# Attention groups every fourth projection unit, projections kept in pairs by VectorE, scores taken out by ScalarE and masked by GpSimd

## The chip, the core and the metric

One core of a Trainium2 chip runs the whole kernel. Its engines are TensorE (PE in the profile, its weight loads PEld), VectorE (DVE), ScalarE (ACT), GpSimd (POOL) and SyncE (SP), which issues most DMAs. Each engine works through its own list of instructions in order, and waits on semaphores that others raise. The metric is the time of one execution on the device in microseconds, the median of several runs.

## What is computed

`x` and `ctx` are 4 x 1024 tokens of 1024 numbers. A gated cross attention is followed by a gated feed-forward layer with shared and routed experts. The change lies in the attention. In it every token attends only within itself: its 16 heads are the sequence.

```python
Q = (layernorm(x) @ Wq.T + bq).reshape(bs, sl, H, HD)      # H = 16, HD = 64
K = (ctx @ Wk.T + bk).reshape(bs, sl, H, HD)
V = (ctx @ Wv.T + bv).reshape(bs, sl, H, HD)
score = jnp.einsum('bshd,bsgd->bshg', Q, K)                # 16 x 16 for each token
weight = softmax(score)
attn = jnp.einsum('bshg,bsgd->bshd', weight, V)
x = x + jnp.tanh(g_xattn[0]) * (attn @ Wo.T + bo)
...                                                        # then the experts, untouched here
```

## The kernel before, in words

Four phases follow one another: the values V, the attention, the output projection with the routing of tokens, and the experts. Matrices are held as pairs of 16-bit floats (`_hi` and `_lo`, the rounded number and the rest), and a product is three matmuls.

The attention runs over 16 blocks (`NBLK`) of 256 tokens. Blocks 0, 1 and 12 to 15 are written out, blocks 2 to 11 are a hardware loop of five turns with two blocks each. Within a block every engine's program is a loop over 16 slots n. In slot n TensorE computes projection unit n: `project`, 24 matmuls over 256 tokens for two heads, units 0 to 7 of Q from `xt`, units 8 to 15 of K from `ct`, into one of four PSUM banks `proj_ps`. A unit's result is scaled, given its bias and kept in `whole` by ScalarE (its even head, two instructions) and VectorE (its odd head, two), then split: `qk_hi` by ScalarE, `qk_lo` by GpSimd.

While block b is projected, the attention of block a = b - 1 runs in four groups i = 0 to 3 of 64 tokens. A group is a chain through four engines:

1. `scores` on TensorE, 24 matmuls into `score_ps`. Four 32x32 squares on the diagonal of each are of use.
2. VectorE adds the mask to the four squares (`sc<-score_ps,mask`) and takes the maximum (`neg_max`).
3. GpSimd `lower`: adds the negative maximum. ScalarE: exponential. VectorE: sums and reciprocals (`inverses`). GpSimd `divide`.
4. VectorE transposes (`sc_t`), ScalarE makes `probs_hi` (in `probs_t`), VectorE `probs_lo`, four instructions each.
5. `weigh` on TensorE, 24 matmuls with the values into `attn_ps`; ScalarE `keep_attn` copies it out and SyncE stores it.

The table `PAIR = [1, 4, 7, 10]` gives the slot of each group's scores, and the lags `SUMMED`, `TURNED`, `SPLIT` and `WEIGHED` say how many slots later each step stands. So the fourth group is weighted in slot 15, and no chain crosses into the next block. In the same slots stands the preparation of the next block: the load of x, its statistics, norm and split (`X_AT`), its transposes by DMA, the split of the context at a block's start (`ct`: ScalarE, then GpSimd), and the load of the values. Blocks 12 to 14 also split early weights of the next phase (`job`, slots 3 and 9), and block 15 the weights `wo`. The last block's own attention (`LAST`) is woven into the first steps of the routing phase.

## Time and profile before

| what | us |
|---|---|
| median of 3 runs | 3148.74 (3146.95 to 3151.18) |
| the profiled execution | 3141.79 |
| its span, first to last instruction | 3139.9 |
| blocks 1 to 11 | 654.4 |
| blocks 12 to 14 | 191.3 |
| block 15 up to the first output projection | 68.9 |

The profile shows one execution on the core. TensorE is busy for 93% of the span, but its matmuls overlap, so a busy TensorE need not be at its pace; the distance from one unit's first matmul to the next one's is what counts. VectorE is busy for 72%, GpSimd 60%, ScalarE 48%. The attention phase lies between 330 and 1290 us.

### The profile page before, as it was taken

Reading aid. Unit: us, or ns where it says so; the run is one execution under the profiler, and the core shown is the slowest. Engines: PE = TensorE matmul, PEld = TensorE weight load, DVE = VectorE, ACT = ScalarE, POOL = GpSimd, SP = SyncE. Lnnn points to the kernel's source line nnn. Section 1 sums busy time; section 2 is a strip of 40 time slices with the busy share of each in tenths; the row PEclk is TensorE's granted clock in tenths of the full one; section 3 lists DMA queues with packets and bytes.
Section 4 is the critical chain, followed back from the end, with each engine's and each line's share of the span. In section 5 each row is a group of like instructions: output and inputs, shape, how many; then the busy total and the mean of one; then the engine's idle time right before and its main releaser. Section 6 shows DMA issues by size and latency. Waiting matters only on the chain.

```text
span 3139.9 us, 79388 instructions
## 1 busy us (share of the span) xinstructions
PE 2927.1 (93%) x29440; PEld 1792.8 (57%) x29440; DVE 2268.0 (72%) x3543; ACT 1496.3 (48%) x2548; POOL 1881.4 (60%) x1664
## 2 busy tenths in 40 slices
PE   6999987988888888799999999999999999999997
PEld 2444776777777677456666646444444444444443
DVE  7877577777677667678888786777767777777774
ACT  4443456556556655421111112555555555555553
POOL 6677545545545444345555565677677777777774
PEclk8999999999999999899999999999999999999999
DMA  4552433423333342454444454889999999999996
GB/s 144 169 177 94 122 79 86 108 72 85 103 81 81 103 117 73 130 143 139 139 138 135 135 142 162 228 238 258 269 247 246 270 254 259 266 266 271 268 277 137
DMA packets 391296, 526.73 MB, mean 168 GB/s; under 512 B 238846, under 2 KB 286974, under 8 KB 382928
## 3 DMA queue, kind: packets, MB, share of 16 engines
q1 hardware_dynamic: 311248, 322.75, 33.3%
q0 software_dynamic: 79872, 201.48, 27.2%
q8 instruction: 129, 2.11, 0.3%
q14 instruction: 47, 0.39, 0.0%
HBM read 356.00 MB, written 201.79 MB: 178 GB/s over the span
## 4 chain that ended last, share of the span: by engine, by line
PE 68%; DVE 12%; issue 10%; ACT 4%; POOL 4%; DMA 1%; SPq 0%; POOLq 0%; ACTq 0%; DVEq 0%
PE eturn_ps L2368 5%; PE v_ps L2379 4%; PE g_ps L2379 4%; PE v_ps L2381 4%; PE v_ps L2380 4%; PE edown_ps L2396 4%; PE edown_ps L2397 4%; PE edown_ps L2398 4%; PE g_ps L2381 3%; PE g_ps L2380 3%; DVE probs_t L1036 3%; PE v_ps L509 3%; PE v_ps L511 3%; PE v_ps L510 3%; DVE sc L1008 3%
## 5 line engine op out<-in xcount | busy, mean ns | idle before, releaser
L2150 POOL DMA_INDIRECT out<-outs,target x252 | 399.3, 1585 | 217.2 <-ACT outs L2247 160.1
L814 POOL TENSOR_TENSOR qk_lo<-whole,qk_hi 128x256 f16<-128x256 f32 x256 | 285.9, 1117 | 333.3 <-ACT qk_hi L895 327.4
L2117 POOL DMA_INDIRECT rows<-rows_dram,index x256 | 391.8, 1530 | 118.7 <-POOL index L2113 60.1
L2269 DVE TENSOR_TENSOR ext_lo<-eturn_ps,ext_hi 128x1024 f16<-128x1024 f32 x254 | 310.5, 1222 | 200.3 <-ACT ext_hi L2204 200.3
L2204 ACT ACTIVATE ext_hi<-eturn_ps 128x1024 f16<-128x1024 f32 x254 | 260.0, 1024 | 145.7 <-PE eturn_ps L2368 145.4
L1098 PE MATMUL proj_ps<-xt,wq_wo_hi 128*128 128x256 f16 x1024 | 286.6, 280 | 18.0 <-issue 16.9
L1098 PE MATMUL proj_ps<-ct,wk_hi 128*128 128x256 f16 x1024 | 288.7, 282 | 0.0
L1099 PE MATMUL proj_ps<-ct,wk_hi 128*128 128x256 f16 x1024 | 287.9, 281 | 0.0
L1099 PE MATMUL proj_ps<-xt,wq_wo_hi 128*128 128x256 f16 x1024 | 285.9, 279 | 1.9 <-issue 1.9
L1100 PE MATMUL proj_ps<-ct,wk_lo 128*128 128x256 f16 x1024 | 287.3, 281 | 0.0
L1100 PE MATMUL proj_ps<-xt,wq_wo_lo 128*128 128x256 f16 x1024 | 285.5, 279 | 0.0
L2247 ACT ACTIVATE outs<-edown_ps,weight 128x512 f32<-128x512 f32 x252 | 173.2, 688 | 226.6 <-PE edown_ps L2398 224.0
L994 DVE TENSOR_SCALAR whole<-proj_ps,bias 64x128 f32<-64x128 f32 x512 | 182.4, 356 | 134.7 <-PE proj_ps L1100 124.6
L1462 POOL DMA_INDIRECT table_dram<-record,entry x192 | 231.0, 1203 | 75.7 <-issue 49.0
L2341 DVE TENSOR_SCALAR outs<-edown_ps,weight 128x512 f32<-128x512 f32 x252 | 189.1, 750 | 104.4 <-PE edown_ps L2398 103.5
L884 ACT ACTIVATE whole<-proj_ps,bias 64x128 f32<-64x128 f32 x512 | 183.1, 358 | 94.4 <-PE proj_ps L1100 89.6
L2264 DVE SCALAR_TENSOR_TENSOR ew_lo<-ew_in,ew_hi 128x2048 f16<-128x2048 f32 (+1 forms) x128 | 223.6, 1747 | 0.4 <-ACT ew_hi L2191 0.4
L1850 PE MATMUL o_ps<-wq_wo_hi,at_hi 128*128 128x512 f16 x512 | 195.9, 383 | 12.4 <-DVE wq_wo_lo L1000 8.3
L1036 DVE TENSOR_TENSOR probs_t<-sc_t,probs_t 32x256 f16<-32x256 f32 x256 | 177.8, 695 | 35.0 <-ACT probs_t L906 31.9
L509 PE MATMUL v_ps<-vw_hi,xo_hi 128*128 128x512 f16 x448 | 172.8, 386 | 29.1 <-DVE vw_lo L416 28.7
L2396 PE MATMUL edown_ps<-ew_hi,h_hi 128*128 128x512 f16 x512 | 194.1, 379 | 2.2 <-DVE h_lo L2282 2.2
L1852 PE MATMUL o_ps<-wq_wo_hi,at_lo 128*128 128x512 f16 x512 | 195.6, 382 | 0.0
(229 smaller groups left out, 8086.7 us busy)
## 6 DMA issues: line engine op xcount, KB each, us to landing
ew_in<-w_up SPq DMA_DIRECT2D x64, 1024.0 KB
ew_in<-w_down SPq DMA_DIRECT2D x64, 512.0 KB
c_in<-ctx_t SPq DMA_DIRECT2D x23, 1024.0 KB, 7.2
v_dram<-vt SPq DMA_DIRECT2D x64, 256.0 KB, 2.3
x_in<-x SPq DMA_DIRECT2D x16, 1024.0 KB, 5.4
values<-v_dram SPq DMA_DIRECT2D x32, 512.0 KB, 8.0
attn_dram<-attn SPq DMA_DIRECT2D x64, 256.0 KB, 2.0
a_in<-attn_dram SPq DMA_DIRECT2D x32, 512.0 KB, 4.2
```

The costliest lines, as they stand in the source:

```text
L509: pe.matmul(out, ch, wh, start=(k == 0), stop=False)
L814: pool.tensor_tensor(part_of_qk(1, b, n), whole_chunk(n), part_of_qk(0, b, n), ALU.subtract).then_inc(qk_lo_made, 1)
L1036: last = dve.tensor_tensor(here[:, 1], square(sc_t, k)[:, i % 2], here[:, 0], ALU.subtract)
L1098: pe.matmul(out, wh, mine[:, 0, k, :], start=(k == 0), stop=False)
L1099: pe.matmul(out, wh, mine[:, 1, k, :], start=False, stop=False)
L1100: last = pe.matmul(out, wl, mine[:, 0, k, :], start=False, stop=(k == KC - 1))
L2117: pool.indirect_dma_start(out=rows[par][:, k, :], out_offset=None, in_=rows_dram, in_offset=bass.IndirectOffsetOnAxis(ap=index[:, par, k:k ...
L2150: pool.indirect_dma_start(out=out, out_offset=bass.IndirectOffsetOnAxis(ap=target[:, k:k + 1], axis=0), in_=outs_of(e)[:, k, :], in_offset ...
L2204: act.activation(by_half(xt_hi, e, k), turned_ps(e, k).rearrange("p h k t -> p k h t"), ACT.Copy).then_inc(xt_hi_made, 1)
L2269: dve.tensor_tensor(by_half(xt_lo, e, k), turned_ps(e, k).rearrange("p h k t -> p k h t"), by_half(xt_hi, e, k), ALU.subtract).then_inc(xt ...
L2379: pe.matmul(out, wh, xt_hi[par][:, c, :], start=(c == 0), stop=False)
L2396: pe.matmul(to, hh, w_hi[:, par, cols], start=True, stop=False)
```

## The change

The groups' scores stand in slots 1, 5, 9 and 13, four slots apart, and the later steps of the fourth group run on into the block after (`due` now returns pairs of block and group, for block b - 1 and for block b - 2). In the last block they stand three slots apart, and what would lie behind slot 15 is done in it. Two projection units share a PSUM bank, and VectorE alone keeps them as a pair, by four instructions that multiply, and add the bias as a broadcast tensor; the halves `qk_hi` and `qk_lo` are made for a pair at a time, in odd slots. `whole` holds two pairs. ScalarE copies the scores' squares out of PSUM (`extract`), GpSimd adds the mask for all of them (`mask_scores`), and VectorE only takes the maximum. The statistics of both x tiles stand in slot 3. The values are loaded in slot 3, behind the store of the old fourth group. The last block's attention in the routing phase gets the same steps.

```diff
-WHOLE = 4
+WHOLE = 2
-PAIR = [1, 4, 7, 10]
-SUMMED, TURNED, SPLIT, WEIGHED = 1, 2, 3, 5
-KEPT_AT = [7, 10, 13, 15]
+PAIRS = UNITS // 2
+MAXED, SUMMED, TURNED, SPLIT, WEIGHED, KEPT = 1, 2, 3, 4, 5, 6
-X_AT = {"stats": (2, 3), "norm": (5, 6), "hi": (7, 10), "lo": (8, 11), "turn": (9, 12)}
+X_AT = {"stats": (3, 3), "norm": (6, 7), "hi": (7, 10), "lo": (8, 11), "turn": (9, 12)}
...
+def due(b, n, lag):
+    found = []
+    if b.register is not None or b.base >= 2:
+        found += [(b.plus(-2), i) for i in range(NP) if 1 + 4 * i + lag - UNITS == n]
+    if b.register is not None or b.base >= 1:
+        apart = 3 if is_last(b) else 4
+        for i in range(NP):
+            at = 1 + apart * i + lag
+            if (min(at, UNITS - 1) if is_last(b) else at) == n:
+                found.append((b.plus(-1), i))
+    return found
...
     def bank(n):
-        return proj_ps[n % BANKS][:, 0:BLK]
+        return proj_ps[n // 2 % BANKS][:, n % 2 * BLK:(n % 2 + 1) * BLK]
...
# SyncE
-            if attend:
-                for half in range(2):
-                    load_values(b.plus(-1), half)
...
+                for a, i in due(b, n, KEPT):
+                    store(a, i)
+                if n == KEPT + 1 + 3 * 4 - UNITS and not is_static(b, 0):
+                    for half in range(2):
+                        load_values(b.plus(-1), half)
...
# GpSimd
+        def mask_scores(a, i):
+            pool.wait_ge(extracted, a.times(NP, i + 1))
+            pool.tensor_tensor(sc[:, i % 2], sc[:, i % 2], mask[:].unsqueeze(1).broadcast_to([P, GROUPS, SQ]),
+                               ALU.add).then_inc(masked, 1)
...
# ScalarE
+        def extract(a, i):
+            act.wait_ge(scored, a.times(2 * NP, 2 * (i + 1)))
+            act.wait_ge(probs_turned, a.times(NP, i - 1))
+            for k in range(P // SQ):
+                last = act.activation(square(sc, k)[:, i % 2], square(score_ps, k)[:, :, k * SQ:(k + 1) * SQ], ACT.Copy)
+            last.then_inc(extracted, 1)
...
# VectorE
+        def keep(b, m):
+            dve.wait_ge(projected, b.times(UNITS, 2 * m + 2))
+            dve.wait_ge(qk_lo_made, b.times(PAIRS, m + 1 - WHOLE))
+            for odd in range(2):
+                rows = slice(odd * HD, (odd + 1) * HD)
+                for half in range(2):
+                    last = dve.scalar_tensor_tensor(
+                        kept(m, half, odd), bank_of_pair(m, half, odd), 1.0 / SCALE,
+                        bias[rows, 2 * m:2 * m + 2].unsqueeze(2).broadcast_to([HD, 2, P]), ALU.mult, ALU.add)
+            last.then_inc(qk_kept, 1)
...
# TensorE
-            pe.wait_ge(even_kept, freed(b, n))
-            pe.wait_ge(odd_kept, freed(b, n))
+            if n % 2 == 0:
+                pe.wait_ge(qk_kept, b.times(PAIRS, n // 2 - BANKS + 1))
...
-                if attend:
-                    for i in due(n, WEIGHED):
-                        weigh(b.plus(-1), i)
-                    for i in due(n, 0):
-                        scores(b.plus(-1), i)
+                for a, i in due(b, n, WEIGHED):
+                    weigh(a, i)
+                for a, i in due(b, n, 0):
+                    scores(a, i)
```

VectorE's order from the start of block 12, before (`whole` is a kept projection, `sc` the scores, `neg_max` their maximum, `sums` and `rsums` the sums and their inverses, `stats` and `moments` the next block's statistics, `up_lo` an early weight):

```order
L994 TENSOR_SCALAR whole<-proj_ps,bias 64x128 x4
L1008 TENSOR_TENSOR sc<-score_ps,mask 32x256 x4
L1014 TENSOR_REDUCE neg_max<-sc 128x8
L994 TENSOR_SCALAR whole<-proj_ps,bias 64x128 x2
L1019 TENSOR_REDUCE sums<-sc 128x8
L1023 RECIPROCAL rsums<-sums 128x8
L969 BN_STATS stats<-x_in 128x6 x2
L975 BN_AGGR moments<-stats 128x2
L994 TENSOR_SCALAR whole<-proj_ps,bias 64x128 x2
L1029 STREAM_TRANSPOSE sc_t<-sc 128x256
L1714 SCALAR_TENSOR_TENSOR up_lo<-early_stage,up_hi 128x1024
```

and after:

```order
L1037 STREAM_TRANSPOSE sc_t<-sc 128x256
L1044 TENSOR_TENSOR probs_t<-sc_t,probs_t 32x8x32 x4
L1022 TENSOR_REDUCE neg_max<-sc 128x8
L1008 SCALAR_TENSOR_TENSOR whole<-proj_ps,bias 64x2x128 x4
L1027 TENSOR_REDUCE sums<-sc 128x8
L1031 RECIPROCAL rsums<-sums 128x8
L1729 SCALAR_TENSOR_TENSOR up_lo<-early_stage,up_hi 128x1024
L981 BN_STATS stats<-x_in 128x6 x2
L987 BN_AGGR moments<-stats 128x2
L981 BN_STATS stats<-x_in 128x6 x2
L987 BN_AGGR moments<-stats 128x2
L1037 STREAM_TRANSPOSE sc_t<-sc 128x256
```

The old fourth group's transposition and `probs_lo` now stand first, the mask's four instructions are gone, a pair's keep stands between group 0's maximum and its sums, and the job and both tiles' statistics stand between its sums and its transposition.

GpSimd's order from the same place, before (`ct` is the context's split, `veps` and `rstd` a tile's deviation; the last row is group 0's division, the adds of `neg_max` its `lower`):

```order
L793 TENSOR_TENSOR ct<-c_in,ct 128x2048
L814 TENSOR_TENSOR qk_lo<-whole,qk_hi 128x128x2
L799 TENSOR_TENSOR sc<-sc,neg_max 128x256
L814 TENSOR_TENSOR qk_lo<-whole,qk_hi 128x128x2
L784 TENSOR_SCALAR veps<-moments 128x1
L789 TENSOR_TENSOR rstd<-veps,power 128x1
L807 TENSOR_TENSOR sc<-sc,rsums 128x256
```

and after:

```order
L801 TENSOR_TENSOR ct<-c_in,ct 128x2048
L807 TENSOR_TENSOR sc<-sc,mask 128x256
L814 TENSOR_TENSOR sc<-sc,neg_max 128x256
L829 TENSOR_TENSOR qk_lo<-whole,qk_hi 128x128x4
L792 TENSOR_SCALAR veps<-moments 128x1
L797 TENSOR_TENSOR rstd<-veps,power 128x1
L792 TENSOR_SCALAR veps<-moments 128x1
L797 TENSOR_TENSOR rstd<-veps,power 128x1
L822 TENSOR_TENSOR sc<-sc,rsums 128x256
```

Group 0's mask now stands behind the context's split, and its division behind the pair's `qk_lo` and both tiles' deviations, where it stood behind one tile's.

SyncE's order from the same place, before:

```order
L692 DMA x_in<-x 128x2x1024
L722 DMA values<-v_dram 128x16x128 x2
L712 DMA c_in<-ctx_t 128x8x256
L1374 DMA early_stage<-w_shared_up 128x2x512 x2
L730 DMA attn_dram<-attn 128x512
```

and after:

```order
L701 DMA x_in<-x 128x2x1024
L721 DMA c_in<-ctx_t 128x8x256
L1381 DMA early_stage<-w_shared_up 128x2x512 x2
L739 DMA attn_dram<-attn 128x512
L731 DMA values<-v_dram 128x16x128 x2
```

The values' loads moved behind the context's load, the early weights and the store of the old fourth group.

## Rows read from the trace of the kernel before

**Rows 1.** Busy time by stretch: length, each engine (instructions), granted clock, DMA share, GB/s.

```profile
330.90:372.80 41.90, 41.89 (x384) 37.56 (x385) 17.76 (x40) 19.82 (x47) 21.28 (x20) 1.00 0.45 120
372.80:1027.20 654.40, 567.89 (x6338) 480.19 (x6336) 476.51 (x991) 388.94 (x953) 324.60 (x319) 0.95 0.34 87
1027.20:1218.50 191.30, 158.67 (x1733) 133.43 (x1730) 133.29 (x276) 111.13 (x267) 88.01 (x87) 0.93 0.38 96
1218.50:1287.40 68.90, 52.14 (x578) 44.29 (x576) 46.27 (x92) 47.44 (x105) 32.67 (x29) 0.88 0.45 142
653.30:656.70 3.40, 3.40 (x18) 2.47 (x17) 2.75 (x8) 1.89 (x6) 1.27 (x2) 0.51 0.15 55
667.00:673.80 6.80, 5.07 (x24) 3.63 (x25) 0.00 (x0) 3.07 (x5) 5.14 (x3) 0.50 0.60 196
```

**Rows 2.** TensorE's waits, blocks 1 to 11: total, times, longest.

```profile
PE attn_ps L1133 <- DVE probs_t L1036: 67.7, 37, 3.4
PE proj_ps L1098 <- issue: 16.9, 4, 5.4
```

**Rows 3.** TensorE's timeline: start, length, instruction, idle before and releaser.

```profile
640.10 0.86 PE L1133 MATMUL attn_ps<-probs_t,values 128*64 128x128 f16 x24 [1.96 <-DVE probs_t L1036]
...
640.89 0.28 PE L1098 MATMUL proj_ps<-ct,wk_hi 128*128 128x256 f16 x1
...
643.62 0.23 PE L1116 MATMUL score_ps<-qk_hi 64*128 64x128 f16 x2
...
644.40 0.28 PE L1098 MATMUL proj_ps<-ct,wk_hi 128*128 128x256 f16 x1
...
652.11 0.86 PE L1133 MATMUL attn_ps<-probs_t,values 128*64 128x128 f16 x24 [2.30 <-DVE probs_t L1036]
...
668.73 0.37 PE L1098 MATMUL proj_ps<-xt,wq_wo_hi 128*128 128x256 f16 x1 [3.73 <-issue]
```

**Rows 4.** Groups by line and shape, blocks 1 to 11: busy, mean ns, idle before.

```profile
L814 POOL TENSOR_TENSOR qk_lo<-whole,qk_hi 128x256 f16<-128x256 f32 x176 | 198.4, 1128 | 231.1 <-ACT qk_hi L895 226.2 <-DVE rsums L1023 1.3
...
L994 DVE TENSOR_SCALAR whole<-proj_ps,bias 64x128 f32<-64x128 f32 x353 | 125.7, 356 | 91.2 <-PE proj_ps L1100 84.0
...
L895 ACT ACTIVATE qk_hi<-whole 128x256 f16<-128x256 f32 x176 | 82.9, 472 | 3.2
...
L1008 DVE TENSOR_TENSOR sc<-score_ps,mask 32x256 f32<-32x256 f32 x176 | 74.0, 420 | 3.7
...
L918 ACT ACTIVATE attn<-attn_ps 64x256 f32<-64x256 f32 x172 | 64.4, 374 | 1.5
...
L793 POOL TENSOR_TENSOR ct<-c_in,ct 128x2048 f16<-128x2048 f32 x11 | 44.7, 4067 | 7.0 <-ACT ct L860 7.0
...
L969 DVE BATCH_NORM_STATS2 stats<-x_in 128x6 f32<-128x512 f32 x44 | 27.6, 668 | 0.0
...
L799 POOL TENSOR_TENSOR sc<-sc,neg_max 128x256 f32<-128x256 f32 x44 | 27.1, 616 | 77.3 <-DVE neg_max L1014 77.3
...
L860 ACT ACTIVATE ct<-c_in 128x2048 f16<-128x2048 f32 x11 | 20.8, 1893 | 0.0
...
L1014 DVE TENSOR_REDUCE neg_max<-sc 128x8 f32<-128x256 f32 x44 | 18.5, 420 | 1.5
```


**Rows 5.** Line 1738: duration min/median/max in ns, first and last start, shapes.

```profile
L1738 DVE SCALAR_TENSOR_TENSOR gated<-up_ps,gsig x32: 393/425/426, 1337.9 to 1941.9; 128x256 f32<-128x256 f32 x32
```

**Rows 6.** VectorE's timeline: `probs_lo` of two groups.

```profile
660.97 3.12 DVE L1036 TENSOR_TENSOR probs_t<-sc_t,probs_t 32x256 f16<-32x256 f32 x4 [1.00 <-ACT probs_t L906]
...
1276.00 1.75 DVE L1036 TENSOR_TENSOR probs_t<-sc_t,probs_t 32x256 f16<-32x256 f32 x4
```

**Rows 7.** Line 722, the values' loads.

```profile
DMA to landing us min/median/max: 4.7/8.0/9.6
```

**Rows 8.** Block 12: timelines of ScalarE and TensorE.

```profile
1046.10 1.06 ACT L1552 ACTIVATE up_hi<-early_stage 128x1024 f16<-128x1024 f32 x1 [0.89 <-DMA early_stage<-w_shared_up]
...
1053.31 1.49 PE L1133 MATMUL attn_ps<-probs_t,values 128*64 128x128 f16 x24 [5.80 <-DVE probs_t L1036]
```

More of the change, by code:

```diff
@@ L96, with is_last @@
 X_SPLIT = (14, 15)
-def due(n, lag):
-    return [i for i, s in enumerate(PAIR) if s + lag == n]
-def freed(b, j):
-    if j >= BANKS:
-        return b.times(UNITS, j - BANKS + 1)
-    last = max(i for i in range(UNITS) if i % BANKS == j)
-    return b.times(UNITS, last + 1 - UNITS)
+def is_last(b):
+    return b.register is None and b.base == NBLK - 1
+def due(b, n, lag):
[9 more added lines that the diff above has]
+    return found
 def tile_at(job, n):
-    slots = X_AT[job]
-    return [slots.index(n)] if n in slots else []
+    return [t for t, slot in enumerate(X_AT[job]) if slot == n]
 def jobs_at(b, n):
@@ L761, in step @@
                         turn(b.plus(1), t)
-                if attend:
-                    for i in [KEPT_AT.index(n)] if n in KEPT_AT else []:
-                        store(b.plus(-1), i)
+                for a, i in due(b, n, KEPT):
[3 more added lines that the diff above has]
+                        load_values(b.plus(-1), half)
                 if n == 0:
@@ L822, in ahead, with step @@
                 split_ctx(Step(0))
-        def step(b, attend, more):
+        def step(b, more):
             if is_static(b, 0):
+                pool.wait_ge(mask_made, 1)
                 pool.wait_ge(projected, 1)
@@ L930, in ahead, with step @@
                 split_x(Step(0), X_SPLIT.index(i))
-        def step(b, attend, more):
-            if is_static(b, 0):
-                act.wait_ge(bias_landed, 16)
-            else:
+        def step(b, more):
+            if not is_static(b, 0):
                 split_ctx(b)
             for n in range(UNITS):
-                keep(b, n)
-                if attend:
-                    for i in due(n, TURNED):
-                        if is_static(b, 1) and i == 0:
-                            act.wait_ge(probs_zeroed, 1)
-                        split_probs(b.plus(-1), i)
-                    for i in due(n, SUMMED):
-                        exps(b.plus(-1), i)
-                if n >= 1:
-                    split_qk(b, n - 1)
-                if attend and n in KEPT_AT:
-                    keep_attn(b.plus(-1), KEPT_AT.index(n))
+                for a, i in due(b, n, TURNED):
+                    if is_static(b, 1) and i == 0:
+                        act.wait_ge(probs_zeroed, 1)
+                    split_probs(a, i)
+                for a, i in due(b, n, SUMMED):
+                    exps(a, i)
+                if n % 2 == 1 and n >= 3:
+                    split_qk(b, (n - 3) // 2)
+                for a, i in due(b, n, KEPT):
+                    keep_attn(a, i)
                 if not more and 0 <= n - WO_SPLIT < KC:
@@ L986, in split_x @@
                               ).then_inc(x_lo_made, 1)
-        def keep(b, n):
-            dve.wait_ge(projected, b.times(UNITS, n + 1))
-            dve.wait_ge(qk_lo_made, b.times(QKC, n + 1 - WHOLE))
-            for half in range(2):
-                last = dve.tensor_scalar(kept(n, half, 1), bank(n)[HD:P, half * P:(half + 1) * P],
-                                         1.0 / SCALE, bias[HD:P, n:n + 1], ALU.mult, ALU.add)
-            last.then_inc(odd_kept, 1)
+        def keep(b, m):
[8 more added lines that the diff above has]
+            last.then_inc(qk_kept, 1)
         def split_wo(m):
@@ L1003, in maxima @@
         def maxima(a, i):
-            dve.wait_ge(scored, a.times(2 * NP, 2 * (i + 1)))
-            dve.wait_ge(probs_turned, a.times(NP, i - 1))
-            for k in range(P // SQ):
-                last = dve.tensor_tensor(square(sc, k)[:, i % 2], square(score_ps, k)[:, :, k * SQ:(k + 1) * SQ],
-                                         square(mask, k).unsqueeze(1).broadcast_to([SQ, GROUPS, SQ]), ALU.add)
-            last.then_inc(extracted, 1)
-            dve.wait_ge(extracted, a.times(NP, i + 1))
+            dve.wait_ge(masked, a.times(NP, i + 1))
             dve.wait_ge(lowered, a.times(NP, i - 1))
@@ L1045, in ahead, with step @@
                 split_x(Step(0), X_SPLIT.index(i))
[L1047 removed]
+        def step(b, more):
             if is_static(b, 0):
                 dve.wait_ge(bias_landed, 16)
[L1050 removed]
             for n in range(UNITS):
[L1052 to L1061 removed]
+                for a, i in due(b, n, MAXED):
+                    maxima(a, i)
+                for a, i in due(b, n, SUMMED):
+                    inverses(a, i)
+                for a, i in due(b, n, TURNED):
+                    turn_probs(a, i)
+                for a, i in due(b, n, SPLIT):
+                    split_probs(a, i)
+                if n % 2 == 0 and n >= 2:
+                    keep(b, n // 2 - 1)
                 if not more and 0 <= n - WO_SPLIT < KC:
@@ L1074, in step @@
                         split_x(b.plus(1), t)
+            keep(b, PAIRS - 1)
         value[3](dve, ahead)
@@ L1500, in first @@
         def first():
+            mask_scores(LAST, 0)
             lower(LAST, 0)
```

116 lines of the change are left out of this document (53 added, 63 removed).

## The prediction, made before the changed kernel was run

> **What bounds the kernel now.** I read the stretches first: where is time lost against TensorE's own pace? In block 0 there is no attention and TensorE never waits: 16 projection units take 41.9 us, 2.62 us each [rows 1]. A group of score matmuls moves the next unit back by 0.78 us (643.62 to 644.40), a group of weighting matmuls by 0.79 us (640.10 to 640.89) [rows 3]; the unit ahead of a score group takes 2.73 (640.89 to 643.62), some 0.09 lost. A block with four groups of both therefore has a floor of 41.9 + 4 x (0.78 + 0.79 + 0.09) = 48.5 us. Blocks 1 to 11 take 654.4 us, 59.5 each [rows 1]: 11.0 us above the floor. Three parts explain it. Weighting waits for `probs_lo`, the last step of the softmax chain: 67.7 us in the eleven blocks, 6.2 a block. The loop turns, where the first projection waits for nothing that the profile names: 16.9 us in four turns, 1.5 a block [rows 2], 3.73 of them at 668.73 [rows 3]. And the granted clock, 0.95 on average: 3.0 us a block; at a loop turn it is 0.50 for 6.8 us [rows 1]. 6.2 + 1.5 + 3.0 = 10.7.
>
> The timeline shows two of the waits, 1.96 and 2.30 us: the groups stand three units (3 x 2.62 + 0.78 + 0.79 = 9.4 us) apart on TensorE but come 12.0 us apart (640.10, 652.11) [rows 3]. VectorE is busy 476.5 of the 654.4 us, GpSimd 324.6, ScalarE 388.9 [rows 1]; none is full. So it is the latency of one group's chain through four engines in a fixed order that binds, and the question is whether the new order has room for it.
>
> **Prices of the change, per block.**
> *Projections.* 32 copies of VectorE at 0.356 us and as many of ScalarE go; VectorE gets 8 pairs of four 64x256 instructions from PSUM. The trace has no such instruction with a broadcast bias. Bounds: 0.356 (64x128 from PSUM [rows 4]) and 0.85 (double the next row). Nearest is a `scalar_tensor_tensor` from PSUM over 256 elements with a plain second operand, 0.425 us [rows 5]. I take it, 0.435 with the gap: 1.74 us a pair, 13.9 a block, where VectorE's half was 11.4. Hidden: a pair's bank is wanted again only eight units later.
> *Scores out, mask.* VectorE loses 16 x 0.420 = 6.7 us [rows 4]. ScalarE copies the four squares: nearest its 64x256 copy from PSUM, 0.374, so 1.5 us a group. GpSimd adds the mask: the add of the maximum has that shape, 0.616 us [rows 4], plus about 0.2 for GpSimd to take up work. The hop makes a group's chain about 0.7 us longer (1.5 + 0.2 + 0.6 against 1.7).
> The trace has GpSimd's add at 0.616 where VectorE passes over 128x256 once in 0.420 [rows 4]: 1.47 times as long. The Trainium skill (GPSIMD Engine Reference, section Elementwise — side-by-side cycle accounting) puts a two-input add on GpSimd at 1.96 times VectorE's, and speaks against such a move; by it the mask would take 0.82 us (an estimate), 0.2 more a group, and the gain below would shrink by up to 9 us. The row is of this very shape, so I keep 0.616.
> *Halves of Q and K.* `qk_hi` goes from 16 x 0.472 to 8 wider ones: 128x2048 takes 1.893, so at most 0.9 ns an element, 0.47 + 0.21 = 0.68 us at 0.8. `qk_lo` on GpSimd: 1.128 on average for 256 elements; bounds for 512 elements 1.2 (twice 0.616) and 2.3 (twice 1.128) [rows 4]. I take 1.9, because the strided read stays.
> VectorE ends near 43.3 - 11.4 - 6.7 + 13.9 = 39 us a block, ScalarE at 35.4 - 11.4 + 6.0 - 2.1 = 28, GpSimd at 29.5 - 18.0 + 15.2 + 2.5 = 29: all below 48.5. So TensorE stays the pace, unless a chain is late.
>
> **The chain in the new order.** A group now has five units from scores to weighting (about 15.3 us), the next starts four units later, and the fourth group is weighted in slot 2 of the block after next. I lay the prices end to end through the orders shown, with T = 0 at the end of a block's last unit, 0.2 us from the last matmul to its reader and 0.2 more wherever GpSimd takes up work. VectorE's passes over 1024 elements of x I take at 1.3, twice the 0.668 of a statistic's 512 [rows 4].
> Crossing the border: keep of the last pair 0.2 to 1.9, its `qk_hi` 2.7, its `qk_lo` 4.7: the first scores want it at 5.3, so no wait (0.6 to spare). ScalarE: split of the context 1.9 us to 4.6, `probs_hi` of the old group 3, four at some 0.4, to 6.3; then VectorE's `probs_lo`, four instructions that take 1.75 us alone and 3.12 beside GpSimd [rows 6]. GpSimd is at its 4.07 us context step, so about 3: ready at 9.4. Weighting wants it at 8.7: wait 0.8.
> Group 0: scores done 6.2, ScalarE's copy 7.8; the mask waits for GpSimd's context step until 9.2; maximum 10.3; then keep of pair 0, and the sums at 12.7. Now both tiles' statistics (4 x 0.668 and two small ones) stand ahead in slot 3, and GpSimd has the pair's `qk_lo` and both deviations ahead of its division: division 17.9, transposition 18.3, keep of pair 1 20.1, `probs_lo` about 23. Weighting wants it at 21.5: wait about 1.6.
> Group 1: scores done 19.1; ScalarE is at group 0's `probs_hi` and a `qk_hi` until 20.8, copies until 22.4; mask behind a `qk_lo` 23.6, maximum 24.1; keep and a norm, sums 27.7; a `qk_lo`, division 29.4; transposition and keep 31.6, x's rest 32.9, `probs_lo` 35.9. Weighting wants it at 35.3: wait 0.6. Group 2, in the same way from 32.9: copy 34.4, mask 35.6, maximum 36.4, sums 39.4, x's rest 40.7, division 42.6, keep 44.8, `probs_lo` 47.6, wanted at 48.0: no wait.
> Sum 0.8 + 1.6 + 0.6 = 3.0 us a block. In the four blocks after a loop turn TensorE itself comes 6 us later, so half of that is covered there: 2.5 on average against 6.2.
> The value loads are now issued in slot 3, behind the store of the old group 3, near T = 15 and no longer at the block's start; both landings last 4.7 to 9.6 us [rows 7]. Alone I put them at 7, T = 22, just ahead of group 0's probabilities. At 9.6 they would be last by 1.5 us.
> The loop turns stay at 1.5 us. Clock: it was at half from 653.3 to 656.7, after the wait of 2.30 us at 652.11 [rows 1, 3]. With shorter waits I keep the loop turns (TensorE busy 5.07 us of the 6.8 at half speed, 2.5 lost, 4 turns in 11 blocks: 0.9) and 0.6 for others.
> New block: 48.5 + 2.5 + 1.5 + 1.5 = 54.0. Gain 5.5 x 11 = **60 us**.
>
> **Blocks 12 to 14** (63.8 each [rows 1]) also split early weights. ScalarE sits at its job of slot 3 until the weights land, 1046.10 in block 12, 18.9 us after its start, and weighting then waits 5.80 us [rows 8]. Now that job stands ahead of group 0's `probs_hi`, the statistics and the division: 18.9 + 1.1 (ScalarE) + 1.3 (VectorE) + 3.3 + 7 = 31 against 21.5: a wait of 9.5, 3.7 worse. The other waits of these blocks shrink to about 1 and a fall stays: 61.2 each. Gain **8 us**.
> **Block 15** up to the first output projection takes 68.9 us [rows 1]; there groups still come every third unit, and waits of about 1.7, 1.8 and 5 remain; ScalarE and VectorE have some 10 us less work ahead of the last weight split: gain **4 us**. The last block's attention in the routing part gains an extra hop and loses VectorE's four instructions: 0, within 3 either way. All else is untouched.
> Sum: 72 us. The profiled execution took 3141.79 us (span 3139.9 and 1.9 around it): 3070. The median of the runs is 3148.74, 0.2% higher, which gives 3077. I predict 3074, between them.
>
> **Rivals.**
> *A. The wait moves to group 0* (15%): statistics, GpSimd and late values add up to over 4 us there and the clock falls behind it each time. Lost: 4.5 - 1.6 in waits and 1.7 (3.4 us at half speed [rows 1]) in 14 blocks: 64 us back, **3138** as its far end, 3106 half way. For it: slot 3 packs everything. Against: no single price need be high but several.
> *B. TensorE never waits* (15%): contention is less than reckoned. 2.5 + 0.6 us more in 11 blocks: **3040**.
> *C. The paired keep is dear* (6%; slower). It stands three times in group 0's chain and twice in each other. From 0.425 us an instruction to 0.70, a pair costs 1.1 us more, group 0 is 3.3 us later and each other 2.2, 9.9 in all; some half of it adds up, since a late TensorE also brings later scores: 5 us a block, about the whole gain, so 0.70 is the point from which it decides. At 0.85, 1.7 a pair, half of 15.3 is 7.7, 2.2 above the gain: 3148.7 + 11 x 2.2 = **3173**. For it: a broadcast operand, not in the trace. Against: both rows from PSUM follow the element count.
> *D. `qk_lo` is cheaper* (4%). Row: 1.128 us for 256 strided elements [rows 4], part of it perhaps fixed. It stands ahead of each division; at 1.3 each wait is about 0.3 shorter, 1 us a block: **3060**. The Trainium skill (GPSIMD Engine Reference, section Performance pitfalls for Q7 kernels) has about 2.9 cycles an element for strided reads on GpSimd, 1.24 us for 512 at its 1.2 GHz (an estimate): by it this rival would hold. The row, 1.128 for half as many, is nearly as long already, so the trace disagrees and it stays a rival.
>
> **How the numbers follow.** My forecast has 60%, 3055 to 3095 by itself: `qk_lo` from 1.2 to 2.3 is 1 us a block either way, late values up to 1.5. Range 3036 to 3112, which leaves out C, the farther half of A and what of B lies below it, some 18%. This measurement tells about 0.2% (6 us) from no change. Faster: the forecast, A, B and D, less a little for A's far end growing, 0.92; same 0.03 and slower 0.05 from C on either side of its point.
>
> **What the new profile would show.** Right: proj_ps units 2.62 us apart without gaps in a row of four; waits for `probs_lo` near 2.5 a block, longest at the first weighting of a new block's groups; the 64x256 keep at 0.42 to 0.45; granted clock above 0.96 in blocks 1 to 11, falls only at loop turns; a wait of 9 us in blocks 12 and 13. Wrong: weighting waits on a DMA (values), keep over 0.6, scores waiting for `qk_lo` at slot 1, or VectorE without idle time.

## The result, and the profile after

The changed kernel takes 3070.6 us (median of 4 runs, 3068.7 to 3074.3) against 3147.8 for the kernel before: a ratio of 0.9758, 95% interval 0.9741 to 0.9774. The prediction was 3074. The total came close partly by luck: errors cancelled, and block 15's gain had the wrong sign.

In the profiled executions the span went from 3139.9 to 3068.7 us. By stretch (columns as in [rows 1]; blocks 1 to 11, blocks 12 to 14, block 15 up to its first output projection):

```profile
373.60:964.90 591.30, 550.89 (x6315) 470.76 (x6314) 417.70 (x809) 356.02 (x681) 295.42 (x273) 0.98 0.40 97
964.90:1139.80 174.90, 154.18 (x1731) 131.00 (x1729) 123.59 (x227) 104.30 (x196) 80.89 (x76) 0.95 0.41 105
1139.80:1217.40 77.60, 54.32 (x602) 45.24 (x599) 47.45 (x79) 46.25 (x84) 31.07 (x24) 0.87 0.42 131
```

Against [rows 1], blocks 1 to 11 gained 63.1 us (59.5 to 53.75 a block), blocks 12 to 14 gained 16.4, and block 15 *lost* 8.7. What follows gained 1.2, and the attention began 0.8 later: 71.2 in all. What TensorE still waits for in blocks 1 to 11, to set beside [rows 2]:

```profile
PE attn_ps L1141 <- DVE probs_t L1044: 26.9, 19, 2.5
PE proj_ps L1106 <- DVE whole L1008: 6.6, 3, 2.3
PE attn_ps L1141 <- DMA values<-v_dram: 3.8, 4, 1.3
PE proj_ps L1106 <- issue: 1.7, 1, 1.7
PE attn_ps L1141 <- issue: 1.3, 1, 1.3
```

The waits for probabilities fell from 67.7 to 26.9 us. The two rows on `proj_ps` are the four loop turns, 8.3 us where [rows 2] has 16.9: the profile names a keep for three of them though the keep that this unit needs, of pair 4 by the code, had ended some 16 us before. Of the waits ahead of weighting, 32.0 us, the trace's single instructions give 14.1 to the old group 3 at the border, 8.5 to group 0 and 9.5 to group 1; group 2 never waits. The waits for probabilities alone, 26.9 / 11 = 2.45 a block, are what the prediction's sign ("near 2.5") asked for; the four on a load of the values stand on its list of signs of being wrong.

The prices, blocks 1 to 11 (line, shapes, count, busy, mean ns, idle before), answering [rows 4, 5, 6]:

```profile
L1008 DVE SCALAR_TENSOR_TENSOR whole<-proj_ps,bias 64x256 f32<-64x256 f32 x352 | 148.4, 422 | 16.2 <-PE proj_ps L1108 10.3
L829 POOL TENSOR_TENSOR qk_lo<-whole,qk_hi 128x512 f16<-128x512 f32 x88 | 144.9, 1647 | 238.6 <-ACT qk_hi L901 238.6
L1044 DVE TENSOR_TENSOR probs_t<-sc_t,probs_t 32x256 f16<-32x256 f32 x172 | 119.5, 695 | 39.9 <-ACT probs_t L920 37.3
L901 ACT ACTIVATE qk_hi<-whole 128x512 f16<-128x512 f32 x88 | 97.6, 1109 | 28.8 <-DVE whole L1008 26.7
...
L807 POOL TENSOR_TENSOR sc<-sc,mask 128x256 f32<-128x256 f32 x44 | 34.8, 790 | 8.6 <-ACT sc L908 8.4
```

The keep cost what was forecast (0.422 for 0.425). `qk_hi` cost 1.11 us, not 0.68, and `qk_lo` 1.65, not 1.9 (1.51 where no instruction of VectorE runs beside it). The border of block 5 (start, length, instruction, idle before; the last line is a stretch, its granted clock the third figure from its end):

```profile
590.32 1.89 ACT L877 ACTIVATE ct<-c_in 128x2048 f16<-128x2048 f32 x1
...
592.12 1.67 ACT L920 ACTIVATE probs_t<-sc_t 32x256 f16<-32x256 f32 x4
592.29 4.07 POOL L801 TENSOR_TENSOR ct<-c_in,ct 128x2048 f16<-128x2048 f32 x1 [0.17 <-ACT ct L877]
...
593.82 4.54 DVE L1044 TENSOR_TENSOR probs_t<-sc_t,probs_t 32x256 f16<-32x256 f32 x4 [3.83 <-ACT probs_t L920]
...
598.41 0.86 PE L1141 MATMUL attn_ps<-probs_t,values 128*64 128x128 f16 x24 [2.26 <-DVE probs_t L1044]
...
598.40:602.00 3.60, 3.59 (x38) 2.69 (x39) 3.46 (x9) 1.79 (x3) 0.74 (x2) 0.61 0.77 261
```

ScalarE splits the context ahead of group 3's high parts; then VectorE's four low parts take 4.54 us, begun while GpSimd is in its 4.07 us step. TensorE waits 2.26 us, and the granted clock behind the wait averages 0.61, a mix of the full level and the half (1.2 GHz).

The four low parts are not slowed evenly. Taken one by one, with the mask that GpSimd does behind the split:

```profile
593.82 2.81 DVE L1044 TENSOR_TENSOR probs_t<-sc_t,probs_t 32x256 f16<-32x256 f32 x1 [3.83 <-ACT probs_t L920]
...
596.31 0.91 POOL L807 TENSOR_TENSOR sc<-sc,mask 128x256 f32<-128x256 f32 x1
...
596.64 0.85 DVE L1044 TENSOR_TENSOR probs_t<-sc_t,probs_t 32x256 f16<-32x256 f32 x1
...
597.50 0.42 DVE L1044 TENSOR_TENSOR probs_t<-sc_t,probs_t 32x256 f16<-32x256 f32 x1
```

The first one ends 0.28 us after GpSimd's split (592.29 + 4.07 = 596.36), the second 0.28 us after the mask, and the last two take 0.42 each. This holds for all 60 low parts of the changed kernel that start inside a split, a `qk_lo` or a step on `sc` of GpSimd (over 0.01 us behind its start, with 0.42 us or more of it still to run): each ends 0.27 to 0.28 us after that step does. The 144 that overlap none of these steps take 0.41 to 0.42. So what such a step costs a chain is the time to the step's end.

### The profile page after: what moved, and what is told of

Read it like the earlier page. It is cut to its first block, busy times and chain, and to the rows that moved or that the text cites. A ratio compares the mean times of both kernels' runs of the same rounds, so it can differ in the third digit from the quotient of the medians.

```text
span 3068.7 us, 77374 instructions
## 1 busy us (share of the span) xinstructions
PE 2905.8 (95%) x29440; PEld 1779.9 (58%) x29440; DVE 2194.7 (72%) x3287; ACT 1452.5 (47%) x2164; POOL 1838.3 (60%) x1600
## 4 chain that ended last, share of the span: by engine, by line
PE 72%; DVE 9%; issue 7%; POOL 5%; ACT 5%; DMA 2%; POOLq 0%; DVEq 0%; SPq 0%; ACTq 0%
PE eturn_ps L2381 5%; PE g_ps L2392 4%; PE v_ps L2392 4%; PE g_ps L2394 4%; PE g_ps L2393 4%; PE v_ps L2394 3%; PE v_ps L2393 3%; PE edown_ps L2411 3%; PE edown_ps L2410 3%; PE edown_ps L2409 3%; DVE whole L1008 3%; PE v_ps L514 3%; PE v_ps L516 3%; PE v_ps L515 3%; PE proj_ps L1106 3%
## 5 line engine op out<-in xcount | busy, mean ns | idle before, releaser
L829 POOL TENSOR_TENSOR qk_lo<-whole,qk_hi 128x512 f16<-128x512 f32 x128 | 209.2, 1634 | 350.3 <-ACT qk_hi L901 350.3
L1106 PE MATMUL proj_ps<-ct,wk_hi 128*128 128x256 f16 x1024 | 280.6, 274 | 0.0
L1107 PE MATMUL proj_ps<-ct,wk_hi 128*128 128x256 f16 x1024 | 279.9, 273 | 0.0
L1108 PE MATMUL proj_ps<-ct,wk_lo 128*128 128x256 f16 x1024 | 279.9, 273 | 0.0
L1008 DVE SCALAR_TENSOR_TENSOR whole<-proj_ps,bias 64x256 f32<-64x256 f32 x512 | 215.9, 422 | 36.7 <-PE proj_ps L1108 28.2
L2381 PEld LDWEIGHTS eturn_ps<-squares,rows 64*128 64x128 f16 x8128 | 132.8, 95 | 109.3 <-DVE ext_lo L2282 74.4
```

Of the source, the lines that this page charges most:

```text
L1008: last = dve.scalar_tensor_tensor(kept(m, half, odd), bank_of_pair(m, half, odd), 1.0 / SCALE, bias[rows, 2 * m:2 * m + 2].unsqueeze(2).br ...
L1106: pe.matmul(out, wh, mine[:, 0, k, :], start=(k == 0), stop=False)
L1107: pe.matmul(out, wh, mine[:, 1, k, :], start=False, stop=False)
L1108: last = pe.matmul(out, wl, mine[:, 0, k, :], start=False, stop=(k == KC - 1))
L2381: last = pe.matmul(turned_ps(e, k)[:, h, c, :], rows[par][half, k, w * D + c * P:w * D + (c + 1) * P], squares[half], start=(w == 0), stop ...
```

## The experiments

One number is set side by side for the runs: the time from the end of a group's score matmuls to the end of its low parts, worked out from the start and end of each instruction in the traces, mean of blocks 3 to 11, us. In the changed order TensorE leaves 14.9 us for it: five projections, one group of scores and one of weights; a wait inside that stretch leaves more.

```
                   group 0   group 1   group 2   group 3
kernel before        13.9      16.8      19.0      19.7
changed kernel       16.0      16.6      14.1      17.0
groups_inside        14.8      18.0      20.4      22.5
mask_vector          18.3      18.5      14.7      17.2
keep_shared          16.4      13.9      14.2      20.1
running_on_alone     16.8      14.0      12.7      16.9
pair_rows            17.9      19.6      20.1      23.5
ctx_later            15.9      18.5      15.3      12.6
divide_only          14.0      13.7      11.3      17.1
all_three            13.1      13.7      11.3      12.6
```

The other four runs lie within 0.8 us of one shown: last_order and no_loop of the changed kernel, group0_early of divide_only, all_no_loop of all_three. The first row shows what the old places cost. With scores every third unit each group queued behind the one before it: its maximum ended 2.3, 7.3, 9.2 and 9.8 us after its scores (groups 0 to 3). Every fourth unit it ends after 4.5, 4.2, 4.1 and 3.2.

The diffs below are excerpts; `...` marks what is left out.

### Which part of the change carries the gain

**groups_inside**, the old places with the rest of the change (values loaded at the block's start, and low parts ahead of the next group's maximum, as both now share a slot):

```diff
-        found += [(b.plus(-2), i) for i in range(NP) if 1 + 4 * i + lag - UNITS == n]
...
+        found += [(b.plus(-1), i) for i in range(NP) if min(1 + 3 * i + lag, UNITS - 1) == n]
...
```

> The changed kernel with its four groups again at slots 1, 4, 7 and 10 and all their steps inside one block, values loaded at the block's start; keep by pairs, extract and mask stay as changed. Theory A (running on carries the gain): the wait for group 3' at the border (2.26 us) goes, but four groups' VectorE work stands in 15 slots again, waits of groups 2 and 3 come back, a block of blocks 1 to 11 takes 56 to 59 us against 53.75: 3095 to 3130 us, ratio to the kernel before 0.983 to 0.994. Rival B (the lighter VectorE alone carries it, 38.0 us of work a block against 43.3): a block takes 53 to 54.5 us, 3062 to 3080 us, ratio 0.973 to 0.979.

Measured: 3234.6 us, 1.0291 (1.0264 to 1.0318). Slower than the kernel *before*, which neither theory allowed. TensorE's waits in its blocks 1 to 11:

```profile
PE attn_ps L1137 <- DVE probs_t L1038: 115.7, 43, 6.2
PE proj_ps L1102 <- DVE whole L1002: 11.9, 4, 3.4
```

So the rest of the change, without running on, is a loss of 90 us. Maxima again end later from group to group: 3.4, 7.3, 11.2 and 11.3 us after the scores. The next three undo the two moves of work between engines while the groups run on.

**mask_vector**: the mask back on VectorE (ScalarE's copies and GpSimd's mask go; mask and maximum stand in the slot of the scores).

```diff
...
+            for k in range(P // SQ):
+                last = dve.tensor_tensor(square(sc, k)[:, i % 2], square(score_ps, k)[:, :, k * SQ:(k + 1) * SQ],
+                                         square(mask, k).unsqueeze(1).broadcast_to([SQ, GROUPS, SQ]), ALU.add)
...
```

> The changed kernel with the scores taken out and masked by VectorE again (four additions of 0.43 us a group, in the slot of the scores), ScalarE's four copies and GpSimd's mask left out; pairs and running on stay. Theory A (VectorE's load carries the gain: 6.9 us more a block): 3 to 5 us a block come back, 3105 to 3140 us, ratio 0.987 to 0.997. Rival B (the chain of a group counts, and it is shorter by some 1.5 us without the extract, the mask and two hand-overs): as the changed kernel or faster, 3055 to 3077 us, ratio 0.971 to 0.978.

Measured: 3092.1 us, 0.9834 (0.981 to 0.9858): theory A's direction at half its size. Groups 0 and 1 now need 18.3 and 18.5 us; their maxima end 6.2 and 6.5 us after the scores, not 4.5 and 4.2.

**keep_shared**: the even heads kept by ScalarE.

```diff
...
+            for c in range(2):
+                n = 2 * m + c
+                for half in range(2):
+                    last = act.activation(kept(m, half, 0)[:, c], bank(n)[0:HD, half * P:(half + 1) * P], ACT.Identity,
+                                          bias=bias[0:HD, n:n + 1], scale=1.0 / SCALE)
...
```

> The changed kernel with the even heads of each pair kept by ScalarE (four of 64x128, 0.36 us each) and the odd ones by VectorE (two of 64x256, 0.42 us): 6.8 us a block less on VectorE, 11.5 us more on ScalarE (then about 44 of 54 us). Theory A (a group's steps on ScalarE, extract, exponential and high parts, now queue behind keeps): 2 to 4 us a block slower, 3095 to 3120 us, ratio 0.983 to 0.991. Rival B (VectorE is still the tighter engine): faster by 1 to 2 us a block, 3045 to 3060 us, ratio 0.967 to 0.972.

Measured: 3095.1 us, 0.9835 (0.9809 to 0.9861): theory A's size, at another place. Groups 0 to 2 wait little (1.1, 0.7 and 0.8 us in all); the border does, where the old group 3 waits 20.7 us and the first scores wait for the last `qk_lo`:

```profile
PE attn_ps L1161 <- DVE probs_t L1063: 22.7, 15, 2.7
PE score_ps L1144 <- POOL qk_lo L830: 19.0, 9, 3.1
```

**running_on_alone**: both edits together.

> The changed kernel with mask_vector's and keep_shared's edits together: scores taken out and masked by VectorE, even heads kept by ScalarE; what is left of the change is the place of the groups (every fourth unit, running on) and the pair's high and low parts in one instruction each. Theory A (the two moves are worth their separate 21 and 25 us): 3105 to 3125 us, ratio 0.987 to 0.993. Rival B (both ease the same engine, so the second one undone costs little): 3090 to 3100 us, ratio 0.982 to 0.986. Rival C (running on needs both: VectorE and ScalarE are then both loaded as before): 3135 us or more, ratio 0.997 and up.

Measured: 3049.6 us, 0.9699 (0.9667 to 0.9731). All three theories were wrong: it is *faster* than the full change, whose interval lies above (0.9741 to 0.9774). What is left in it, running on with a pair's high and low parts in one instruction each, carries the whole gain and more, some 96 us; the two moves together cost 21. How much of the 96 the pair's instructions carry was not run apart. Each move undone alone costs 21 to 25 us. The busy times fit one engine being left too full, which is a reading and not shown, as the order on the engines differs too. From 400 to 900 us VectorE is busy for 402 us in mask_vector, ScalarE for 392 in keep_shared; undone together it is 330 and 353:

```profile
400.00:900.00 500.00, 472.03 (x5455) 404.14 (x5454) 330.16 (x701) 352.69 (x751) 216.11 (x197) 0.99 0.40 99
```

Group 1 shows where the moves lose: 16.6 us against 14.0. Of the 2.7 us, the paired keep of 1.73 us, which stands twice between the chain's steps on VectorE, makes 1.7 (0.87 there in running_on_alone); the low parts make 1.7 more, as they now run beside GpSimd (3.40 against 1.70 us); the maximum comes 0.6 sooner, and the rest, 0.2 the other way, lies around GpSimd's division. Whether the moves still cost once the waits below are gone was not run.

### What makes a pair's steps dear

**pair_rows**: the two instructions of a pair walk head by head.

```diff
-        return whole[:, m % WHOLE].rearrange("p c o t -> p t (c o)")
+        return whole[:, m % WHOLE].rearrange("p c o t -> p (c o) t")
-        return qk[i][:, b.base % 2, m // (PAIRS // 2), :, head:head + 4]
+        return qk[i][:, b.base % 2, m // (PAIRS // 2), :, head:head + 4].rearrange("p t h -> p h t")
```

> The changed kernel with the two 128x512 instructions of a pair walking head by head (128 elements in a row read from the kept pair, written with a gap) in place of token by token (four heads read with a gap, written together). It tells what makes the pair's high part 1.10 us (forecast 0.68) and its low part 1.63 us. Theory A (the order of the walk sets the price): the high part falls to 0.7 to 0.85 us, the low part to 1.1 to 1.4 us. Rival B (the number of elements sets it): 1.10 and 1.63 us stay. By either, the time stays within 0.4% of the changed kernel, 3060 to 3080 us, ratio 0.972 to 0.979, as both steps end well before the scores that need them.

Measured: 3233.1 us, 1.028 (1.0254 to 1.0305). The walk sets the price, in the other direction, and "off the path" was wrong:

```profile
L829 POOL TENSOR_TENSOR qk_lo<-whole,qk_hi 128x512 f16<-128x512 f32 x88 | 213.2, 2423 | 333.0 <-ACT qk_hi L901 333.0
L901 ACT ACTIVATE qk_hi<-whole 128x512 f16<-128x512 f32 x87 | 208.5, 2397 | 29.1 <-DVE whole L1008 26.8
L1124 PE MATMUL score_ps<-qk_hi 64*128 64x128 f16 x352 | 36.9, 236 | 52.3 <-POOL qk_lo L829 52.3
```

Rows read whole and written with gaps cost 2.40 us on ScalarE against 1.11; scores wait up to 6.1 us for the last pair. The border had 0.6 us to spare by the prediction's own count; the expectation forgot it.

### The waits that are left

**ctx_later**: the context split leaves the border.

```diff
# SyncE
+                if n == 4 and more:
+                    load_ctx(b.plus(1))
...
# GpSimd
+                if n == 3 and not is_static(b, 0):
+                    split_ctx(b)
...
# ScalarE
+                if n == 1 and not is_static(b, 0):
+                    split_ctx(b)
...
```

> The changed kernel with the split of the context tile taken out of the border: its high part on ScalarE behind group 0's extract in slot 1, its low part on GpSimd at the start of slot 3, and on SyncE the next context load (in the last block the first loads of the output weights) in slot 4, behind the values. Theory A (the border wait comes from the 1.89 us of the high part ahead of group 3's high parts, and from VectorE's four low parts taking 4.5 us beside GpSimd's 4.07 us): the wait of 2.26 us ahead of group 3' falls under 0.5 in each block and most of the half-speed units behind it go, 25 to 37 us less: 3034 to 3048 us, ratio 0.964 to 0.969. Rival B (TensorE, no longer held at the border, waits as much for group 0 or 1): 3060 to 3072 us, ratio 0.972 to 0.976.

Measured: 3068.7 us, 0.9758 (0.9742 to 0.9774): rival B. The border wait is gone from every block (group 3 needs 12.6 us: its low parts start 1.8 sooner and take 1.71 us, not 4.4), yet groups 0 and 1 wait instead, 15.1 and 23.4 us where they waited 8.5 and 9.5:

```profile
PE attn_ps L1141 <- DVE probs_t L1044: 32.1, 17, 3.0
PE attn_ps L1141 <- DMA values<-v_dram: 6.3, 4, 2.2
```

**group0_early** and **divide_only**: a group's division first in its slot on GpSimd; group0_early also loads the values ahead of the store.

```diff
+                for a, i in due(b, n, SUMMED):
+                    divide(a, i)
                 if n % 2 == 1 and n >= 3:
                     split_qk(b, (n - 3) // 2)
...
-                for a, i in due(b, n, SUMMED):
-                    divide(a, i)
```

> The changed kernel with the values' loads ahead of the store of group 3' on SyncE, and group 0's division ahead of the pair's low part and of the statistics on GpSimd. Theory A (group 0 waits for the values, 0.7 to 1.3 us in blocks 3, 4, 6, 8 and 10, and in blocks 12 to 14, 5.1, 2.5 and 5.1 us, for its own probabilities, which this brings forward by up to 4 us): 6 to 14 us less, 3057 to 3065 us, ratio 0.971 to 0.974. Rival B (what group 0 no longer waits, group 1 does, whose wait is 0.5 to 1.7 us now): within 4 us of the changed kernel, 3066 to 3072 us.

> The changed kernel with one of the two edits of group0_early: on GpSimd a group's division ahead of the pair's low part and of the statistics; the values' loads stay behind the store. Theory A (the division's place is what groups 0 and 1 waited for: the low part waits for ScalarE, which waits for VectorE's keep, and the division stood behind it): the waits for probabilities of groups 0 and 1 go, 3036 to 3046 us, ratio 0.965 to 0.968. Rival B (the earlier values carried half of the 33 us): blocks wait 0.7 to 1.3 us for the values in most blocks, 3048 to 3058 us, ratio 0.969 to 0.972.

Measured: 3037.2 us, 0.9653 (0.9636 to 0.9669), over twice the most that was expected; divide_only 3041.0 us, 0.967 (0.9639 to 0.97), theory A. The place of the division is nearly all of it. Of the waits of groups 0 and 1 for probabilities in blocks 1 to 11, one of 0.66 us is left. Group 0 still waits 0.4 to 1.1 us in most blocks, where the profile names the values or nothing, much as rival B had it; with the earlier loads of group0_early these waits are gone. That is 3.8 us between the two runs, whose intervals overlap. Group 1 of block 9 in the changed kernel, ScalarE, VectorE and GpSimd:

```profile
830.90 1.13 ACT L901 ACTIVATE qk_hi<-whole 128x512 f16<-128x512 f32 x1 [0.55 <-DVE whole L1008]
...
832.07 0.20 DVE L1031 RECIPROCAL rsums<-sums 128x8 f32<-128x8 f32 x1
...
832.21 1.53 POOL L829 TENSOR_TENSOR qk_lo<-whole,qk_hi 128x512 f16<-128x512 f32 x1 [2.31 <-ACT qk_hi L901]
833.70 1.06 POOL L822 TENSOR_TENSOR sc<-sc,rsums 128x256 f32<-128x256 f32 x1
```

and GpSimd in divide_only:

```profile
816.14 0.97 POOL L822 TENSOR_TENSOR sc<-sc,rsums 128x256 f32<-128x256 f32 x1 [2.56 <-DVE rsums L1031]
817.07 1.52 POOL L829 TENSOR_TENSOR qk_lo<-whole,qk_hi 128x512 f16<-128x512 f32 x1
```

GpSimd was idle for 2.31 us, waiting for the high part of a pair that nobody needs soon, with the division behind it. The division starts 1.4 to 4.3 us after its sums in the changed kernel (means of the four groups), 0.18 in divide_only. The next group gains as well: ScalarE, no longer late with the high parts of the group before, is free when its scores end, and group 1's maximum ends 2.96 us after them, not 4.18.

**last_order**: on VectorE the low parts ahead of the next group's maximum where they share a slot, as they do in block 15 alone.

```diff
+                for a, i in due(b, n, SPLIT):
+                    split_probs(a, i)
                 for a, i in due(b, n, MAXED):
                     maxima(a, i)
...
-                for a, i in due(b, n, SPLIT):
-                    split_probs(a, i)
```

> The changed kernel with VectorE's steps of one slot in another order: low parts first, then maximum, sums, turn. Only in the last block, whose groups stand every third unit, do the low parts of a group and the maximum of the next one share a slot. Theory A (the low parts wait behind a maximum whose scores are not out yet: 2.49 and 7.39 us ahead of groups 1 and 2 in block 15): these two waits shrink to under 3 us together, block 15 up to the first output projection takes 68 to 71 us against 77.7: 3060 to 3064 us, ratio 0.972 to 0.974. Rival B (the output weights are ready last whatever TensorE did before): the first output projection waits longer, and under 2 us are gained: 3068 to 3073 us.

Measured: 3068.9 us, 0.975 (0.9733 to 0.9766), not told from the changed kernel. In the changed kernel, block 15, VectorE:

```profile
1184.51 1.73 DVE L1008 SCALAR_TENSOR_TENSOR whole<-proj_ps,bias 64x256 f32<-64x256 f32 x4
1188.89 1.23 DVE L1015 SCALAR_TENSOR_TENSOR wq_wo_lo<-c_in,wq_wo_hi 128x1024 f16<-128x1024 f32 x1 [2.65 <-ACT wq_wo_hi L883]
1191.35 0.42 DVE L1022 TENSOR_REDUCE neg_max<-sc 128x8 f32<-128x256 f32 x1 [1.24 <-POOL sc L807]
1191.69 3.24 DVE L1044 TENSOR_TENSOR probs_t<-sc_t,probs_t 32x256 f16<-32x256 f32 x4
```

Group 2's high parts were done at 1186.2 (ScalarE's row at 1184.51, 1.69 us long), but its low parts stand behind a weight split that waits 2.65 us for ScalarE, and behind a maximum that waits for the mask. Turning the order round took away the waits of groups 0 and 1 in block 15 (0.84 and 2.49 us), but the weight split still stands ahead: group 2 waits 6.8 us for 7.4, group 3 3.6 for 2.4. Block 15 up to its first output projection takes 75.0 us for 77.7, not the 68 to 71 of theory A. The wait ahead of that projection stays at 7.9 us (8.0), so rival B's mechanism did not act either, though the time lies in its range.

**no_loop**: blocks 2 to 11 written out.

```diff
-PEELED_END = 4
+PEELED_END = 14
```

> The changed kernel with blocks 2 to 11 written out one after the other in place of a loop of five turns. Theory A (a turn costs TensorE the 1.7 to 2.3 us that it waits ahead of the first projection of blocks 4, 6, 8 and 10, and nothing takes its place): 8 to 12 us less, 3058 to 3063 us, ratio 0.971 to 0.973. Rival B (the wait of the turn hides the border's, and blocks 4, 6, 8 and 10 then wait 2.26 us for group 3' like the others): within 4 us of the changed kernel, 3067 to 3075 us, ratio 0.974 to 0.977.

Measured: 3069.4 us, 0.9761 (0.9744 to 0.9777): rival B. No wait at a turn is left, and the blocks that had one wait for group 3 like the others: each of blocks 2 to 11 takes 53.4 to 53.5 us.

**all_three**: ctx_later, last_order and group0_early.

> The changed kernel with the three edits of ctx_later, last_order and group0_early together. Theory A (the border wait of 2.26 us and the waits of groups 0 and 1 have separate causes, the context split's place and the division's place behind a pair's low part; ctx_later alone gained nothing since the second wait took over): no block of 1 to 11 waits for probabilities, a block takes 48.5 to 51 us, 25 to 35 us less than group0_early: 3002 to 3014 us, ratio 0.954 to 0.958. Rival B (GpSimd's 4.07 us split in slot 3, ahead of group 0's division, brings the wait for group 0 back): 3028 to 3040 us, ratio 0.962 to 0.967.

Measured: 3006.5 us, 0.9562 (0.9533 to 0.9592): theory A. Apart the three edits gained 2, 2 and 33 us (the first two not told from nothing), together 64. Blocks 1 to 11 have no wait but the turns; the first row belongs to block 12, which the stretch just reaches:

```profile
PE attn_ps L1141 <- DVE probs_t L1044: 4.3, 1, 4.3
PE proj_ps L1106 <- DVE whole L1008: 4.2, 2, 2.1
PE proj_ps L1106 <- issue: 3.4, 2, 1.7
```

**all_no_loop**: the same, written out.

> The kernel of all_three with blocks 2 to 11 written out one after the other, as in no_loop. Theory A (in no_loop a turn's wait was replaced by the border's, which all_three doesn't have, so now the turns' four waits of 1.7 to 2.1 us and what stands at the first two peeled blocks go for good): 6 to 10 us less than all_three, blocks 2 to 11 each at 49.05 us, 2996 to 3001 us, ratio 0.951 to 0.954. Rival B (a turn's time is that of fetching new instructions, and written out each block still has new ones to fetch): waits of the same kind stand at other places, within 3 us of all_three, 3003 to 3009 us, ratio 0.955 to 0.958.

Measured: 2996.5 us, 0.9529 (0.95 to 0.9557): theory A. The view of TensorE's waits has no row at all for blocks 1 to 11, and blocks 2 to 11 take 49.04 us each. The wait belongs to the turn: blocks that are written out show none. This is the fastest version, 148 us under the kernel before, measured beside it.

## Why the prediction came out as it did

Per block of 1 to 11 the forecast was 48.5 + 2.5 + 1.5 + 1.5 = 54.0 us. Measured were a floor of 49.04, waits ahead of weighting of 32.0 / 11 = 2.91 and turns of 8.3 / 11 = 0.75. Of what is left of 53.75, 1.05, six projection units of about 4.3 us in place of 2.63 make 0.9, the clock's; the rest is not traced. Against the forecast that is +0.54, +0.41, -0.75 and -0.45: that they nearly cancel is luck. The chain itself was read well: its sums give 16.8, 16.8 and 14.7 us from scores to low parts for groups 0, 1 and 2, and the trace has 16.0, 16.6 and 14.1.

- **The floor** is 49.04 (all_no_loop): the unit ahead of a weighting group takes 2.72 us too, not only the one ahead of a score group.
- **The border's wait, forecast 0.8, is mis-sized**: 2.26 us wherever no turn covers it, 1.3 on average. The step that failed is "about 3" for the low parts beside GpSimd's context step: they took 4.5, as the first one ends only with that step. Redone with this hold and the prediction's own times (an estimate: split's end at 8.9 to 9.2, then 0.28 + 0.85 + 0.42 + 0.42), the low parts are ready at 10.9 to 11.2 and the wait is 2.2 to 2.5. The order of ScalarE's steps ahead of them was read rightly.
- **Groups 0 and 1** were forecast at 1.6 and 0.6 and waited 0.8 and 0.9 on average; part of what group 0 needs was given by the border's wait ahead of it, as ctx_later shows. Named as a rival (A), this wait stayed small only because another one stood in front. Group 2's "no wait" held. The values were last in four blocks, by 0.7 to 1.3 us, as the prediction had allowed.
- **The loop turns "stay at 1.5"** failed: 0.75. Why a turn costs 2.1 us where it cost 4.2 before is open.
- **"Falls only at loop turns"** failed: a unit of 4.3 us instead of 2.63 follows the border's wait in blocks 2, 5, 7 and 11, and group 0's in block 1; of the four turns only that of block 6 has one.
- **Blocks 12 to 14**, forecast 8, gained 16.4: group 0 waited 5.1, 2.5 and 5.1 us, not 9.5. The failing term is the 18.9 us at which ScalarE's weight job was put, the time of the kernel before: its load is issued 9.6 us after the start of block 12 (12.1 before), and the job starts at 16.1, waiting for nothing. That is 2.8 of the 4.4 us in block 12; most of the rest is the border's wait, 2.27 us there and not 0.8, which also delays the time at which group 0 is wanted. The job's row:

```profile
980.94 1.06 ACT L1563 ACTIVATE up_hi<-early_stage 128x1024 f16<-128x1024 f32 x1
```

- **Block 15**, forecast to gain 4, lost 8.7: the prediction took its waits as 1.7, 1.8 and 5, and missed that groups every third unit, with chains one slot longer, put a group's low parts behind the next one's maximum and a weight split. Measured were 2.2 for the old group 3, then 0.8, 2.5, 7.4 and 2.4. The wait ahead of the first output projection, which less work was to shorten, stayed (8.3 before, 8.0 after).
- **Rival B**, that TensorE never waits, failed in the changed kernel (32.0 us of waits ahead of weighting); blocks 2 to 11 of all_no_loop are what it described.
- **Rival C** had the right place, a pair's keep inside the chain, and was set aside on price alone. The keep cost 0.422 us as forecast, yet running_on_alone shows that keep and mask together cost 21 us. The prediction laid out the new order but never the old steps in it, so it could not see which part paid.
- **The mask** took 0.79 us on average, 0.72 alone and about 0.9 beside a low part, where the row of the same shape that carried the estimate is still at 0.615. The Trainium skill (GPSIMD Engine Reference, section Elementwise — side-by-side cycle accounting) led to an estimate of 0.82; alone, the mask lies halfway between the two.
- **Rival D** asked whether `qk_lo` is cheaper. The Trainium skill (GPSIMD Engine Reference, section Performance pitfalls for Q7 kernels) led to an estimate of 1.24 us for strided reads; the measurement decides, 1.65 us on average and 1.51 with VectorE out of the way, and 2.42 in pair_rows, where the reads of the kept pair are whole rows and the writes have the gaps.

## What to carry to other kernels

Lay each chain end to end against the time that the pacing engine leaves it, and look on every in-order engine for a step that nobody needs soon, waits itself, and stands ahead of one that is on the chain: moving one line on GpSimd was worth 30 us. A wait that is taken away may only uncover the next one, so fixes that are worth nothing alone (2 and 2 us) have to be tried together with the others (some 27 us more than the sum; which of the two brought it was not run apart). Test the parts of a bundled change apart and in pairs: here running on and the pair's instructions carried more than the whole gain, and the two moves only looked useful while each was undone alone.

## What the runs showed of the hardware

- ScalarE's 128x512 high part took 1.11 us written four heads together and 2.40 us written with gaps between single elements, although the second reads whole rows; GpSimd's low part took 1.65 and 2.42.
- VectorE's four low parts took 1.71 us alone, 2.9 to 3.4 on average beside GpSimd's `qk_lo`, and 4.1 to 5.0 beside its 4.07 us context step, while the keep from PSUM stayed at 0.422 on average. It is single instructions that are held: a low part (0.42 us alone) that starts inside a step of GpSimd ended 0.27 to 0.28 us after it, in all 60 cases of the changed kernel, and one that waited so took up to 2.8 us.
- A turn of the loop cost TensorE 1.7 to 2.3 us in the changed kernel (3.7 to 5.4 before); with the same blocks written out (no_loop, all_no_loop) no wait was seen ahead of a block's first projection.
